# A two-layer graph network: four gathers of every 128 by single rows, with offsets multiplied once

## The chip, the cores and the metric

The kernel runs on one core of a Trainium2 chip (trn2). The metric is device time in microseconds, the median over runs of the whole kernel. Engines are named as the profile names them: PE is TensorE, PEld its weight loads, DVE is VectorE, ACT is ScalarE, POOL is GpSimd and SP is SyncE. A "q" behind an engine's name (SPq, ACTq, POOLq) is that engine's sequencer, which waits, computes addresses in registers and issues DMAs. Every engine runs its own instructions in order and waits for the others on semaphores.

## The reference

12,500 nodes have 64 features each; 400,000 edges, sorted by destination, have a source, a destination and 32 attributes. Two layers follow each other, each ahead of a residual addition:

```python
# layer 0
x_t = mlp2(h)                                  # per node, h = relu(layernorm(x))
e_t = leaky_relu(edge_attr @ W1e + b1e, 0.1) @ W2e + b2e
msgs = x_t[src] * e_t * dp_scale
out  = h + segment_sum(msgs, dst) * res_w      # then a layer norm with gamma, beta
# layer 1, h again normed and relu'd
edge = concat([h[dst], h[src] - h[dst]])
out  = segment_max(relu(edge @ W1 + b1) @ W2 + b2, dst)
```

So each layer must fetch one row of 64 floats (256 bytes) for each of the 400,000 edges, from a table in HBM, at the place `src[e]`.

## The kernel before

**Tiles.** The sorted edges are cut into two streams, which run side by side, one in the upper and one in the lower half of the partitions. A tile is 512 edges of each stream; there are 391 tiles (`ST`) in a layer. Within a tile the 1,024 edges are 8 columns (`HT`) of 128: a gather fetches one column, that is 128 rows, one into each partition.

**Rounds.** `supertiles` lays out the tiles for each engine: the first 16 tiles (round 0) written out, rounds 1 to 22 as a loop of 16 tiles (`U`), then round 23 and 7 tiles more written out (`FULL` = 24, `TAIL` = 7). `m` is the tile's place in its round, `i` the round.

**A tile of layer 0.** POOL issues the 8 gathers (`gather`, L396 to L408) from `node_table` by the indices in `idx_sb`; each is one indirect DMA, whose descriptors POOL writes. PE turns the landed rows over (L707, four transposes, semaphore `xT_done`); DVE multiplies them by the edges' transformed attributes (L968), copies the indices of the tile after next (`copy_idx`, L939), runs the segmented sum as a scan (L978) and prepares a histogram of destinations (L950, L961). The edge MLP runs one tile ahead: PE (L734) into `bank[0]`, ACT adds the bias into `hid_sb` (L551), DVE applies the leaky ReLU in place, both of its inputs being `hid_sb` in SBUF (`leaky`, L887), PE (L740), ACT (L557). ACT also copies the scanned rows out (L496), stores them (L501), loads the masks and attributes, and writes one tile's worth of zeros (256 KB) to `first_rows` (L570). POOL's gathers for tile t may be issued when the indices of t are copied and PE has turned over tile t-2.

**Layer 1** has the same frame with `node_table1`: POOL's gathers, PE's transposes, DVE's addition (L1091) and two scans (L1084, L1103), ACT's ReLU (L629), and no zero-fill and no histogram. Between the layers stands a stage on the nodes; its first step gathers from `scan_rows`, and it scatters rows into the zeroed `first_rows`.

**Rows without POOL.** One column (the last, 128 rows) of three tiles of every round is not gathered by POOL. `X_AT = (7, 11, 15)` are their places in the round. SP fetches the rows of m = 7 and m = 15, ACT those of m = 11: they load source numbers from `row_idx` into registers (32 at a time on SP, 8 or 12 on ACT; L329) and issue one DMA of 256 bytes for each (L334 on SP, L529 on ACT). `ACT_STEPS` deals ACT's 128 rows out over 14 tiles. SP takes up a block of 128 rows as soon as the same slot of the round before has been turned over (`used`, L326), so it may run up to a round ahead of PE. The three tiles have buffers of their own (`got_x`, in `sq_sb` and `same_sb`), and in round 0 only m = 15 is helped in this way. That makes 24 + 23 + 23 = 70 columns in a layer that POOL leaves out, of 391 x 8 = 3,128.

Of the kernel before, what the change touches and what calls it, by code (L numbers as in the profile page):

```python
# [8 lines left out]
U32 = mybir.dt.uint32  # L9
ALU = mybir.AluOpType  # L10
# [3 lines left out]
P = 128  # L14
SC = 512
# [4 lines left out]
U = 16  # L20
ROWS_PER_LOAD = 32
# [12 lines left out]
def build(nc, x, src_streams, dst, attr_streams, W1n, b1n, W2n, b2n, W1e, b1e, W2e, b2e,  # L34
# [19 lines left out]
    PLAIN_ODD = [m for m in range(1, U, 2) if m not in X_AT]  # L54
    assert P % ROWS_PER_LOAD == 0 and TAIL <= X_AT[0] and FULL >= 3 and U == 16 and SE // HC < P - 1
# [9 lines left out]
    first_rows = nc.dram_tensor("first_rows", (2 * SE + P * NC, D), F32, kind="Internal").ap()  # L65
    seg_rows = nc.dram_tensor("seg_rows", (2, SE), BF16, kind="Internal").ap()

    with ExitStack() as ctx:
# [67 lines left out]
        b1e_sb = sb("b1e_sb", [P, 1])  # L136
        b2e_sb = sb("b2e_sb", [P, 1])
# [9 lines left out]
        got_x = [sq_sb[:, 0:SC], same_sb[:, 0:2 * SC].bitcast(F32), sq_sb[:, SC:2 * SC]]  # L147
        row_idx = [sb(f"row_idx{i}", [1, P], I32) for i in range(3)]
# [29 lines left out]
        got_x_in, row_idx_in, rows_in = sems("got_x_in", 3), sems("row_idx_in", 3), [sems(f"rows_in{b}") for b in range(3)]  # L178
        hid_lin = sem("hid_lin")
# [13 lines left out]
        got1_x_in, row1_idx_in, rows1_in = sems("got1_x_in", 3), sems("row1_idx_in", 3), [sems(f"rows1_in{b}") for b in range(3)]  # L193
# [25 lines left out]
        def gathered_into(k, m):
            return got_x[X_AT.index(m)] if m in X_AT else got_sb[k]  # L220

        def gather_landed(landed, landed_x, k, m):
            return landed_x[X_AT.index(m)] if m in X_AT else landed[k]

        def gather_count(u, k, i, m):

            if m in X_AT[:-1]:
                return i * ((HT - 1) * 16) + HT * 16
            if m == X_AT[-1]:
                return i * ((HT - 1) * 16) + (HT - 1) * 16  # L230
            if k:
                return i * (len(PLAIN_ODD) * HT * 16) + (PLAIN_ODD.index(m) + 1) * HT * 16
            return u * (HT * 16) + HT * 16

        def rows_count(i, m):

            return i * (P // 2 * 16) + (P // 2 * 16 if m == X_AT[-1] else 0)
# [34 lines left out]
        def _(sp):  # L272
# [45 lines left out]
            def fetch_row_idx(i, b, landed):  # L318
                sp.dma_start(row_idx[b][:, :], hw_src[bass.ds(i * 3 + b, 1), :]).then_inc(landed[b], 16)

            def fetch_rows(i, b, table, idx_landed, used, landed, more):

                sp.wait_ge(idx_landed[b], i * 16 + (16 if b == 2 else 0))
                sp.nop(nofuse=True)
                if since(i, 1):
                    sp.wait_ge(used, (i - 1) * U + X_AT[b] + 1)  # L326
                sp.nop(nofuse=True)
                for q in range(P // ROWS_PER_LOAD):
                    _, vals = nc.values_load_multi_w_load_instructions(  # L329
                        row_idx[b][0:1, q * ROWS_PER_LOAD:(q + 1) * ROWS_PER_LOAD], engines=[mybir.EngineType.SP],  # L330
                        min_val=0, max_val=N - 1, skip_runtime_bounds_check_because="an edge's source is a node")
# [845 lines left out]
```

## Time and profile before

| | us |
|---|---|
| median of 3 runs | 8229.49 (8226.95 to 8230.4) |
| the profiled execution | 8240.98 |
| its span, first to last instruction | 8239.2 |
| POOL busy | 6123.2 (74% of the span) |
| PE busy | 4855.1 (59%) |
| DVE busy | 3481.2 (42%) |
| ACT busy | 1767.1 (21%) |

How to read it: the profile is one execution. The share of a busy engine says little by itself. A gather shows POOL busy for some 0.95 us, and then 0.30 us of "issue" in which nothing is waited for, so a POOL that never waits looks three quarters busy. SP has no busy time at all in the table, since issuing DMAs isn't counted; its work is seen in the timeline of its queue and in the time it waits. The profile's page divides the span into 40 slices: slices 1 to 19 are layer 0 (POOL at 7 tenths, DVE at 4 or 5), slice 20 and 21 the stage on the nodes, the rest layer 1 (POOL at 7 tenths, DVE at 3).

### The profile page before, as it was taken

To read this page: it belongs to the slowest core of one execution; us is meant where nothing else is said; L and a number is where in the kernel's file an instruction comes from. 1 tells how busy PE (TensorE), PEld (TensorE's weight loads), DVE (VectorE), ACT (ScalarE), POOL (GpSimd) and SP (SyncE) were. 2 spreads that over 40 slices of the span, in tenths; PEclk is the share of its full clock that TensorE was granted. 3 is DMA by queue.
4 is the path that set the end of the run, shared out by engine and by line. 5 is a ranking of instruction groups with operands and counts; after the bars stand their busy time and mean duration, and the time that the engine had idled before them with its cause. 6 is when DMAs were issued, how large, how long until landed. Compare 5 with 4: busy or idle time off the path is not lost.

```text
span 8239.2 us, 126160 instructions
## 1 busy us (share of the span) xinstructions
PE 4855.1 (59%) x15268; PEld 2549.4 (31%) x15268; DVE 3481.2 (42%) x4599; ACT 1767.1 (21%) x2882; POOL 6123.2 (74%) x6432
## 2 busy tenths in 40 slices
PE   6666666666666666666335555555555555555551
PEld 4333333333333333333212222322232222223330
DVE  5545455454544554554623333333333333333333
ACT  2111111111111111111112222222222222222220
POOL 3777777777777777777777777777777777777776
PEclk9665566656666656556555555555555555555555
DMA  3333333333333333333213333333333333333332
GB/s 83 95 94 95 95 94 95 94 95 95 95 92 94 95 95 94 95 94 93 56 52 80 83 81 81 81 82 81 81 81 83 82 83 81 81 81 81 81 81 52
DMA packets 508226, 702.18 MB, mean 85 GB/s; under 512 B 174860, under 2 KB 176692, under 8 KB 507192
## 3 DMA queue, kind: packets, MB, share of 16 engines
q10 hardware_dynamic: 272070, 464.66, 16.4%
q0 software_dynamic: 205312, 210.65, 14.8%
q1 hardware_dynamic: 30066, 20.29, 0.9%
q14 instruction: 753, 6.17, 0.2%
q8 instruction: 25, 0.41, 0.0%
HBM read 373.81 MB, written 321.17 MB: 84 GB/s over the span
## 4 chain that ended last, share of the span: by engine, by line
POOL 51%; issue 22%; DMA 13%; PE 9%; DVE 4%; POOLq 0%; ACT 0%; ACTq 0%; DVEq 0%; SPq 0%
POOL got_sb L406 41%; DMA got_sb<-node_table,idx_sb 10%; PE psum L707 8%; POOL sq_sb L406 6%; POOL same_sb L406 3%; DMA sq_sb<-node_table,idx_sb 2%; DVE msg_sb L968 2%; POOL agg_sb L434 1%; DMA same_sb<-node_table,idx_sb 1%; POOL first_rows L427 1%; PE psum L685 0%; DVE idx_sb L939 0%; PE psum L674 0%; PE psum L703 0%; DVE h_sb L877 0%
## 5 line engine op out<-in xcount | busy, mean ns | idle before, releaser
L406 POOL DMA_INDIRECT got_sb<-node_table,idx_sb x5104 | 4854.4, 951 | 1679.1 <-issue 1445.5
L707 PE MATMUL psum<-ident,got_sb 128*128 128x128 f32 x2552 | 710.9, 434 | 2305.7 <-DMA got_sb<-node_table,idx_sb 2305.7
L707 PEld LDWEIGHTS psum<-ident,got_sb 128*128 128x128 f32 x2552 | 456.1, 217 | 2852.5 <-DMA got_sb<-node_table,idx_sb 2720.9
L1084 DVE TENSOR_TENSOR_SCAN held_sb<-psum,held_sb,eT_sb 128x512 f32<-128x512 f32 x390 | 500.1, 1282 | 1353.7 <-ACT eT_sb L623 1353.7
L496 ACT ACTIVATE rows_sb<-psum 128x512 f32<-128x512 f32 x782 | 460.0, 588 | 2310.3 <-PE psum L707 2021.9
L968 DVE TENSOR_TENSOR msg_sb<-eT_sb,psum 128x512 f32<-128x512 f32 x391 | 268.8, 687 | 1604.9 <-PE psum L707 1596.5
L707 PE MATMUL psum<-ident,run_sb 128*128 128x128 f32 x3128 | 827.1, 420 | 3.4 <-DVE run_sb L1103 2.1
L406 POOL DMA_INDIRECT sq_sb<-node_table,idx_sb x674 | 640.4, 950 | 205.4 <-issue 196.6
L843 PE MATMUL psum<-act_sb,W_sb 128*128 128x512 f32 x782 | 752.0, 1065 | 22.3 <-ACT act_sb L629 22.2
L1091 DVE TENSOR_TENSOR hid_sb<-held_sb,psum 128x512 f32<-128x512 f32 x391 | 268.8, 687 | 1162.1 <-PE psum L707 1162.1
L740 PE MATMUL psum<-hid_sb,W2e_sb 128*128 128x512 f32 x782 | 727.5, 1034 | 11.2 <-DVE hid_sb L887 11.2
L629 ACT ACTIVATE act_sb<-hid_sb 128x512 f32<-128x512 f32 x391 | 246.0, 629 | 2073.3 <-DVE hid_sb L1091 1904.4
L707 PEld LDWEIGHTS psum<-ident,run_sb 128*128 128x128 f32 x3128 | 676.7, 229 | 5.4 <-DVE run_sb L1103 3.7
L734 PE MATMUL psum<-attr_sb,W1e_sb 64*128 64x512 f32 x782 | 618.5, 880 | 0.7 <-DVE agg_sb L895 0.7
L703 PE MATMUL psum<-seg_sb,sel 3*128 3x512 bf16 x782 | 428.2, 548 | 250.6 <-DMA seg_sb<-seg_rows 249.2
L978 DVE TENSOR_TENSOR_SCAN run_sb<-psum,run_sb,msg_sb 128x512 f32<-128x512 f32 x390 | 500.3, 1283 | 5.4 <-PE psum L707 3.0
L1103 DVE TENSOR_TENSOR_SCAN run_sb<-psum,run_sb,msg_sb 128x512 f32<-128x512 f32 x390 | 491.3, 1260 | 10.4 <-ACT msg_sb L641 9.7
L707 PE MATMUL psum<-ident,held_in 128*128 128x128 f32 x1564 | 435.7, 434 | 84.7 <-DMA held_in<-first_rows 84.7
L950 DVE TENSOR_TENSOR hot_hi<-psum,hi_sb 128x1000 bf16<-128x1000 f32 x391 | 465.8, 1191 | 0.0
L887 DVE SCALAR_TENSOR_TENSOR hid_sb<-hid_sb 128x512 f32<-128x512 f32 x391 | 271.0, 693 | 330.0 <-ACT hid_sb L551 328.6
L557 ACT ACTIVATE eT_sb<-psum,b2e_sb 128x512 f32<-128x512 f32 x391 | 268.7, 687 | 650.5 <-PE psum L740 524.2
L707 PEld LDWEIGHTS psum<-ident,held_in 128*128 128x128 f32 x1564 | 279.2, 216 | 411.3 <-issue 326.3
(148 smaller groups left out, 4499.6 us busy)
## 6 DMA issues: line engine op xcount, KB each, us to landing
scan_rows<-rows_sb ACTq DMA_DIRECT2D x782, 256.0 KB
sq_sb<-node_table SPq DMA_DIRECT2D x12032, 0.2 KB
first_rows<-zeros ACTq DMA_DIRECT2D x391, 256.0 KB
held_in<-first_rows ACTq DMA_DIRECT2D x391, 256.0 KB
same_sb<-node_table ACTq DMA_DIRECT2D x5888, 0.2 KB
got_sb<-node_table,idx_sb POOLq DMA_INDIRECT x5104
attr_sb<-in_attr_streams ACTq DMA_DIRECT2D x391, 128.0 KB
seg_sb<-seg_rows ACTq DMA_DIRECT2D x782, 2.0 KB
```

The lines of the kernel that those rows point to most:

```text
L406: pool.indirect_dma_start(gathered_into(k, m)[:, c * D:(c + 1) * D], None, table, bass.IndirectOffsetOnAxis(ap=idx_sb[k][:, s * J + j:s * ...
L496: act.activation(rows_sb[k][:, :], bank[6][:, :], ACT.Copy).then_inc(ready, 1)
L703: return pe.matmul(bank[b][:, :], sel[:, :, :].rearrange("r s d -> r (s d)"), seg_sb[k][:, :], start=True, stop=True)
L707: last = pe.transpose(bank[b][:, j * P:(j + 1) * P], rows(j), ident[:, :])
L734: pe.matmul(bank[0][:, :], W1e_sb[:, :], attr_sb[k][:, :], start=True, stop=True).then_inc(hid_mm, 1)
L740: pe.matmul(bank[1][:, :], W2e_sb[:, :], hid_sb[:, :], start=True, stop=True).then_inc(e_mm, 1)
L843: pe.matmul(bank[5][:, :], W2_sb[:, :], act_sb[:, :], start=True, stop=True).then_inc(m_mm, 1)
L950: V.tensor_tensor(out_t[:, 0:n, :], iota_ps[:, 0:width].unsqueeze(1).broadcast_to((P, n, width)), col[:, bass.ds(t * HT, n)].unsqueeze(2). ...
L968: V.tensor_tensor(msg_sb[:, :].rearrange("f (p j) -> f p j", j=J), eT_sb[:, :].rearrange("f (p j) -> f p j", j=J), edge_order(bank[2 + k]) ...
L978: V.tensor_tensor_scan(run_sb[k][:, :], bank[4][:, :], msg_sb[:, :], start, ALU.mult, ALU.add).then_inc(run_done, 1)
L1084: V.tensor_tensor_scan(held_sb[k][:, :], bank[0][:, :], aT_sb[:, :], start, ALU.mult, ALU.add).then_inc(held_done, 1)
L1103: V.tensor_tensor_scan(run_sb[k][:, :], bank[1][:, :], msg_sb[:, :], start, ALU.min, ALU.max).then_inc(run1_done, 1)
```

## The change

1. **Four columns of every round.** `X_AT` becomes (3, 7, 11, 15), in rounds 1 to 23; round 0 and the tail are gathered by POOL in full. POOL leaves out 4 x 23 = 92 columns of a layer.
2. **Who fetches.** SP takes 128, 128 and 96 rows of the first three blocks (`SP_SHARES`), ACT the 128 of the fourth and the last 32 of the third (`ACT_SHARES`): 352 and 160 rows of a round, where it was 256 and 128. `ACT_STEPS` now has rows in all 16 tiles.
3. **Offsets.** `hw_src` is loaded once, DVE multiplies it by 256 (the bytes of a row), and it is stored as `row_offsets`. The registers hold byte offsets, and the row DMAs read 256 one-byte elements from a table seen as bytes, so no multiplication stands ahead of each of them.
4. **Where rows land.** All gathers go into `got_sb` again, except the last two columns of the four helped tiles, which go into slots of `agg_sb` (not otherwise used during the layers), with one block of 128 columns for each of the four. SP's index rows lie there too.
5. **Zero-fill.** It moves from ACT (256 KB in each tile) to SP: the first 16 tiles and the tail as five DMAs before the first fetch, then four of 1 MB in a round, between SP's blocks.
6. **The leaky ReLU of layer 0.** ACT now writes 0.1 (x + b) into `hid_sb`, and DVE takes the larger of that and x + b, with x read from PSUM (`bank[0]`), where it took the product and the maximum of one SBUF tile.

```diff
+X_AT = (3, 7, 11, 15)
...
-    X_AT = (7, 11, 15)
-    ACT_X = 1
-    ACT_STEPS = {12: (0, 12), 13: (12, 8), 14: (20, 8), 15: (28, 12), 0: (40, 8), 1: (48, 8), 2: (56, 12), 3: (68, 8), 4: (76, 8),
-                 5: (84, 12), 6: (96, 8), 7: (104, 8), 8: (112, 8), 9: (120, 8)}
+    SP_SHARES = [(0, 0, P), (1, 0, P), (2, 0, 96)]
+    ACT_SHARES = [(3, 0, P), (2, 96, P)]
+    ACT_STEPS = {0: (0, 0, 12), 1: (0, 12, 8), 2: (0, 20, 12), 3: (0, 32, 8), 4: (0, 40, 12), 5: (0, 52, 8), 6: (0, 60, 12),
+                 7: (0, 72, 8), 8: (0, 80, 8), 9: (0, 88, 12), 10: (0, 100, 8), 11: (0, 108, 12), 12: (0, 120, 8),
+                 13: (1, 0, 8), 14: (1, 8, 12), 15: (1, 20, 12)}
...
-        got_x = [sq_sb[:, 0:SC], same_sb[:, 0:2 * SC].bitcast(F32), sq_sb[:, SC:2 * SC]]
+        last_block = [agg_sb[:, b * 2 * D:(b + 1) * 2 * D] for b in range(NB)]
...
         def by_rows(i, m):
-            return m in X_AT and (m == X_AT[-1] or since(i, 1))
+            return m in X_AT and (not isinstance(i, int) or 1 <= i < FULL)
+        def gathered_into(k, m, c):
+            return last_block[X_AT.index(m)][:, (c - HT + 2) * D:(c - HT + 3) * D] if m in X_AT and c >= HT - 2 else got_sb[k][:, c * D:(c + 1) * D]
...
+            sp.wait_ge(offsets_scaled, 1)
+            sp.dma_start(row_offsets, offsets_sb[:, :]).then_inc(offsets_stored, 16)
             sp.wait_ge(prep_step, 2)
...
                     for r in range(ROWS_PER_LOAD):
-                        p = q * ROWS_PER_LOAD + r
-                        sp.dma_start(got_x[b][p:p + 1, (HT - 1) * D:HT * D], table[bass.ds(vals[r], 1), :]).then_inc(landed[b][p * 2 // P], 16)
+                        p = p0 + q + r
+                        sp.dma_start(last_block[b][p:p + 1, D:2 * D].bitcast(U8), table_bytes[:, bass.ds(vals[r], ROW_BYTES)]).then_inc(landed[b][p * 2 // P], 16)
...
+            def zero_fill(t, n):
+                rows = first_rows[bass.ds(t * (2 * SC), n * 2 * SC), :].rearrange("(p e j) d -> p e (j d)", p=P, e=n)
+                sp.dma_start(rows, zeros[:, :].unsqueeze(1).broadcast_to((P, n, SC))).then_inc(zeroed, 16)
...
                 with sp.Fori(1, FULL - 1) as i:
-                    fetch_rows(i, 0, table, idx_landed, used, landed, True)
-                    fetch_rows(i, 2, table, idx_landed, used, landed, True)
+                    for n in range(len(SP_SHARES)):
+                        fetch_rows(i, n, table_bytes, idx_landed, used, landed, True)
+                        beside(i, n)
...
-                act.activation(hid_sb[:, :], bank[0][:, :], ACT.Identity, bias=b1e_sb[:, :]).then_inc(hid_lin, 1)
+                act.activation(hid_sb[:, :], bank[0][:, :], ACT.Identity, bias=b1e_slope[:, :], scale=SLOPE).then_inc(hid_lin, 1)
...
-                act.dma_start(tile_rows(first_rows, t), zeros[:, :]).then_inc(zeroed, 16)
...
             def edge_hid(t, u, k):
                 pe.wait_ge(attr_in[k], u * 16 + 16)
                 if since(t, 1):
-                    pe.wait_ge(hid_lin, t)
+                    pe.wait_ge(hid_ready, t)
...
                 dve.wait_ge(hid_lin, t + 1)
-                leaky(hid_sb, hid_ready)
+                V.scalar_tensor_tensor(hid_sb[:, :], bank[0][:, :], b1e_sb[:, :], hid_sb[:, :], ALU.add, ALU.max).then_inc(hid_ready, 1)
```

The order of instructions at two places. First SP's queue in the loop of layer 0, at the seam between two blocks, in the kernel before. `row_idx` are the source numbers, `sq_sb` the buffer of the helped tile; the last two rows (ISA is the multiplication) stand there 32 times over behind each load.

```order
L319 ISA
L319 DMA row_idx<-in_hw_src 1x128
L323 REGISTER_ALU
L326 REGISTER_ALU
L329 TENSOR_LOAD row_idx
L334 ISA
L334 DMA sq_sb<-node_table 1x64
```

The same seam in the changed kernel, with `agg_sb` in the place of both buffers:

```order
L330 ISA
L330 DMA agg_sb<-row_offsets 1x128
L351 ISA
L351 DMA first_rows<-zeros 512x1x512
L337 REGISTER_ALU
L340 TENSOR_LOAD agg_sb
L345 DMA agg_sb<-node_table 1x256 x32
```

The ISA ahead of each row's DMA is gone, and a zero-fill of 1 MB with an address computation stands between the blocks (two of them behind the third block). There are three blocks in a round (4, 4 and 3 loads) where there were two (4 and 4).

Second, POOL's gathers in the loop, three tiles in a row around a helped one (m = 6 to 8) in the kernel before:

```order
L398 REGISTER_ALU
L406 DMA got_sb<-node_table,idx_sb 128x64 x8
L398 REGISTER_ALU
L406 DMA sq_sb<-node_table,idx_sb 128x64 x7
L398 REGISTER_ALU
L406 DMA got_sb<-node_table,idx_sb 128x64 x8
```

And in the changed kernel, at m = 2 to 4:

```order
L428 REGISTER_ALU
L434 DMA got_sb<-node_table,idx_sb 128x64 x8
L428 REGISTER_ALU
L434 DMA got_sb<-node_table,idx_sb 128x64 x6
L434 DMA agg_sb<-node_table,idx_sb 128x64
L428 REGISTER_ALU
L434 DMA got_sb<-node_table,idx_sb 128x64 x8
```

A helped tile has 7 gathers as before, the seventh into `agg_sb`; in the loop it comes at m = 3, 7, 11 and 15, where m = 3 had 8 gathers.

## Rows read from the trace of the kernel before

**Rows 1.** The page: busy time by engine, and the chain that ended last by engine.

```profile
PE 4855.1 (59%) x15268; PEld 2549.4 (31%) x15268; DVE 3481.2 (42%) x4599; ACT 1767.1 (21%) x2882; POOL 6123.2 (74%) x6432
POOL 51%; issue 22%; DMA 13%; PE 9%; DVE 4%; POOLq 0%; ACT 0%; ACTq 0%; DVEq 0%; SPq 0%
```

**Rows 2.** Timeline, POOL: start us, us, engine, line, operation [idle before <-releaser].

```profile
1107.34 0.94 POOL L406 DMA_INDIRECT got_sb<-node_table,idx_sb  x1 [0.30 <-issue]
1108.59 0.94 POOL L406 DMA_INDIRECT got_sb<-node_table,idx_sb  x1 [0.30 <-issue]
...
1112.34 0.95 POOL L406 DMA_INDIRECT got_sb<-node_table,idx_sb  x1 [0.30 <-issue]
```

**Rows 3.** Line L406 (the gathers) in source order: landing times.

```profile
DMA to landing us min/median/max: 2.3/2.5/3.5
```

**Rows 4.** Timeline, DVE and PE, around the same gathers.

```profile
1103.00 0.29 DVE L939 COPY idx_sb<-idx_all 128x8 int32 x1
...
1107.67 0.69 DVE L887 SCALAR_TENSOR_TENSOR hid_sb<-hid_sb 128x512 f32<-128x512 f32 x1 [1.06 <-ACT hid_sb L551]
1112.21 0.69 DVE L968 TENSOR_TENSOR msg_sb<-eT_sb,psum 128x512 f32<-128x512 f32 x1 [3.85 <-PE psum L707]
...
1111.06 1.11 PE L707 MATMUL psum<-ident,got_sb 128*128 128x128 f32 x4 [2.55 <-DMA got_sb<-node_table,idx_sb]
```

**Rows 5.** Windows, L406 alone, layer 0 and layer 1: POOL busy (x), PEclk, DMA, GB/s.

```profile
146.00:3760.00 3614.00, 2738.86 (x2870) 0.61 0.35 94
4301.00:8100.00 3799.00, 2855.44 (x3023) 0.54 0.32 81
```

**Rows 6.** Timeline, DVE and POOL, early in layer 0.

```profile
262.18 0.69 DVE L887 SCALAR_TENSOR_TENSOR hid_sb<-hid_sb 128x512 f32<-128x512 f32 x1 [0.57 <-ACT hid_sb L551]
...
262.50 1.19 POOL L406 DMA_INDIRECT got_sb<-node_table,idx_sb  x1 [0.30 <-issue]
```

**Rows 7.** Lines L334 and L329 (SP's row fetches): duration ns min/median/max, first and last start us.

```profile
L334 SPq FUSED_REGOPS  x12032: 37/37/51, 134.3 to 7916.7; - x198
L334 SPq MOVE sq_sb<-node_table x12032: 29/29/38, 134.4 to 7916.8; - x198
L334 SPq DMA_DIRECT2D sq_sb<-node_table x12032: 224/225/372, 134.4 to 7916.9; - x198
...
L329 SPq TENSOR_LOAD <-row_idx x376: 2027/2122/3066, 132.2 to 7901.5; - x188
```

**Rows 8.** Timeline of SP's queue over one round of layer 0.

```profile
1006.39 60.45 SPq L334 DMA_DIRECT2D sq_sb<-node_table  x128
...
1084.91 59.93 SPq L334 DMA_DIRECT2D sq_sb<-node_table  x128
...
1163.44 1.54 SPq L334 DMA_DIRECT2D sq_sb<-node_table  x4
```

**Rows 9.** Waits of SP's queue: line <- releaser: us in total, times, longest.

```profile
SPq L327 <- PE psum L707: 1355.8, 92, 100.2
```

**Rows 10.** Line L570, the zero-fill on ACT's queue.

```profile
L570 ACTq DMA_DIRECT2D first_rows<-zeros x391: 338/385/607, 139.2 to 3990.4; - x196
L570 ACTq FUSED_REGOPS  x352: 46/51/51, 310.0 to 3762.8; - x176
```

**Rows 11.** Timeline of SP's queue at the start.

```profile
0.82 5.11 SPq L277 DMA_DIRECT2D x_sb<-in_x  x10
...
6.38 0.28 SPq L280 DMA_DIRECT2D prev_sb<-in_dst  x1
6.70 13.96 SPq L281 DMA_DIRECT2D idx_all<-in_src_streams  x1
```

**Rows 12.** Timeline of ACT and its queue, a tile with 12 rows.

```profile
1106.95 0.69 ACT L551 ACTIVATE hid_sb<-psum,b1e_sb 128x512 f32<-128x512 f32 x1 [0.70 <-PE psum L734]
...
1109.07 5.08 ACTq L529 DMA_DIRECT2D same_sb<-node_table  x12
...
1117.09 0.68 ACT L551 ACTIVATE hid_sb<-psum,b1e_sb 128x512 f32<-128x512 f32 x1
```

More of the change, by code:

```diff
@@ L49, in build @@
     FULL, TAIL = ST // U, ST % U
-    X_AT = (7, 11, 15)
-    ACT_X = 1
-    ACT_STEPS = {12: (0, 12), 13: (12, 8), 14: (20, 8), 15: (28, 12), 0: (40, 8), 1: (48, 8), 2: (56, 12), 3: (68, 8), 4: (76, 8),
-                 5: (84, 12), 6: (96, 8), 7: (104, 8), 8: (112, 8), 9: (120, 8)}
-    PLAIN_ODD = [m for m in range(1, U, 2) if m not in X_AT]
-    assert P % ROWS_PER_LOAD == 0 and TAIL <= X_AT[0] and FULL >= 3 and U == 16 and SE // HC < P - 1
+    NB = len(X_AT)
+    HALF_ROWS = P // 2 * 16
+    ROW_BYTES = 4 * D
+    SP_SHARES = [(0, 0, P), (1, 0, P), (2, 0, 96)]
[3 more added lines that the diff above has]
+                 13: (1, 0, 8), 14: (1, 8, 12), 15: (1, 20, 12)}
+    ACT_INDEX_AT = {13: 0, 0: 1}
+    ZERO_TILES = U // NB
+    assert P % ROWS_PER_LOAD == 0 and FULL * NB <= P and 0 < TAIL and FULL >= 3 and U == 16 and SE // HC < P - 1
     H_LAST = HC - HT * (ST - 1)
@@ L177, in build @@
         zeroed = sem("zeroed")
-        got_x_in, row_idx_in, rows_in = sems("got_x_in", 3), sems("row_idx_in", 3), [sems(f"rows_in{b}") for b in range(3)]
-        hid_lin = sem("hid_lin")
+        rows_in = [sems(f"rows_in{b}") for b in range(NB)]
+        sp_idx_in, act_idx_in = sems("sp_idx_in", len(SP_SHARES)), sems("act_idx_in", len(ACT_SHARES))
+        offsets_in, offsets_scaled, offsets_stored = sem("offsets_in"), sem("offsets_scaled"), sem("offsets_stored")
+        hid_lin, slope_ready = sem("hid_lin"), sem("slope_ready")
         hid_mm, hid_ready, e_mm, e_ready, mask_done = [sem(s) for s in ("hid_mm", "hid_ready", "e_mm", "e_ready", "mask_done")]
@@ L215, in by_rows @@
         def by_rows(i, m):
-            return m in X_AT and (m == X_AT[-1] or since(i, 1))
[L219 to L223, printed above, removed]
-        def gather_count(u, k, i, m):
[L227 to L237, printed above, removed]
+            return m in X_AT and (not isinstance(i, int) or 1 <= i < FULL)
+        def gathered_into(k, m, c):
+            return last_block[X_AT.index(m)][:, (c - HT + 2) * D:(c - HT + 3) * D] if m in X_AT and c >= HT - 2 else got_sb[k][:, c * D:(c + 1) * D]
+        def gather_count(u, k, i, m):
+            full = u * (HT * 16) + HT * 16
+            if k == 0 or (isinstance(i, int) and i == 0):
+                return full
+            if isinstance(i, int) and i == FULL:
+                return full - (FULL - 1) * (NB * 16)
+            return i * (U // 2 * HT * 16 - NB * 16) + (m // 2 + 1) * (HT * 16) + NB * 16 - sum(x <= m for x in X_AT) * 16
         def blocks(t, c0, n=CH):
@@ L324, in fetch_rows @@
+            def fetch_rows(i, n, table_bytes, idx_landed, used, landed, more):
+                b, p0, p1 = SP_SHARES[n]
+                sp.wait_ge(idx_landed[n], i * 16)
                 sp.nop(nofuse=True)
-                if since(i, 1):
-                    sp.wait_ge(used, (i - 1) * U + X_AT[b] + 1)
+                sp.wait_ge(used, (i - 1) * U + X_AT[b] + 1)
                 sp.nop(nofuse=True)
-                for q in range(P // ROWS_PER_LOAD):
+                for q in range(0, p1 - p0, ROWS_PER_LOAD):
@@ L349, in _, with zero_beside @@
+            def zero_beside(i, n):
+                zero_round(i, n)
+                if n == len(SP_SHARES) - 1:
+                    zero_round(i, n + 1)
+            sp.wait_ge(pool_const, 1)
+            for n in range(NB):
+                zero_round(0, n)
+            zero_fill(FULL * U, TAIL)
+            sp.wait_ge(offsets_stored, 16)
             sp.wait_ge(table_stored, 32 * NCH)
-            all_rows(node_table, row_idx_in, xT_done, rows_in)
+            all_rows(node_table, sp_idx_in, xT_done, rows_in, zero_beside)
@@ L400, in gather @@
                     pool.wait_ge(used, t - 1)
-                if m == X_AT[ACT_X] and not since(i, 1):
-                    pool.wait_ge(same_stored, 64)
                 pool.nop(nofuse=True)
```

107 lines of the change are left out of this document (62 added, 45 removed).

## The prediction

> **What bounds the kernel now.** I read the chain that ended last first. Its largest part is POOL, with 51%, and 22% more is "issue", time in which nothing is waited for [rows 1]. The timeline of POOL shows what that issue is: the gathers start 1.25 us apart, 0.94 us of work and 0.30 us of issue, and none waits for another engine [rows 2]. So the kernel lasts as long as POOL has gathers. The 13% DMA and 9% PE of the chain are steps by which it crosses from one gather to another through a landing, transposes and a copy of indices; that path has slack. The gather that starts at 1107.34 is the last of its tile: it ends at 1108.28, lands 2.5 us later (the median) and PE takes it up at 1111.06 [rows 2 to 4]. So the one at 1108.59 is the first of the next tile, and the indices it needs were there at 1103.29 [rows 4], 5.3 us before. Helped tiles are the shortest, so the 5.3 us is about the least that POOL has in hand.
>
> I then compared POOL in the two layers. The mean gather takes 2738.86/2870 = 954.3 ns in layer 0 and 2855.44/3023 = 944.6 ns in layer 1 [rows 5]. The timeline shows where the 9.7 ns come from. The gather at 262.50 took 1.19 us instead of 0.94; it began while DVE's leaky ReLU ran (262.18 to 262.87) [rows 6]. A gather that was already under way when L887 began (1107.34 against 1107.67) took 0.94, and one that began during the multiplication L968, with one input in SBUF and one in PSUM, took 0.95 [rows 2, 4]. So a gather that begins during an operation with both inputs in SBUF loses some 0.25 us.
>
> **The change, part by part.** I make the sum against the profiled execution, 8240.98 us with 8239.2 of span; it is 11.5 us above the median of 8229.49, and I take the differences over to the median as they are.
>
> *Gathers.* POOL leaves out 4 columns in rounds 1 to 23, that is 92 of a layer, where it left out 70. That is 22 fewer in each layer, 44 in all, at 1.25 us from start to start [rows 2]: 55.0 us less, all of it on the chain.
>
> *Leaky ReLU.* DVE's operation gets x from PSUM and keeps one input in SBUF, as L968 has, which delays no gather [rows 2, 4]. If the delays go, layer 0 gets (954.3 - 944.6) ns x 2,870 = 28 us shorter [rows 5]. If they stay, nothing. I take 28, since L968 is the nearest row. The new wait of PE, `hid_ready` in the place of `hid_lin`, was met already by the second matmul of the same edges; nothing for it. On DVE the operation takes about as long as before (0.69 us for L887 and for L968 [rows 4]).
>
> The Trainium skill, "SBUF — State Buffer", section "Who interferes with whom", has it that a DVE instruction with two SBUF inputs contends with a GpSimd instruction that reads SBUF, and that the second to be issued is blocked entirely; the section before adds about 115 ns behind the end of DVE's. By that the gather at 262.50 would have lost 0.37 + 0.115 = 0.49 us; it lost 0.25 [rows 6]. The direction agrees and the size doesn't: scaled by that, the gain would be an estimated 56 us and not 28. The trace has the size.
>
> *SP.* This is the critical cost. SP's round is now 157.05 us (1006.39 to 1163.44) with two blocks of 128 rows [rows 8], and it waits 1355.8/92 = 14.7 us before each [rows 9]. So a block keeps it busy for 157.05/2 - 14.7 = 63.8 us. The changed kernel gives it 352 rows of a round. At the present price that is 63.8 x 352/128 = 175 us, more than the 155.0 us that POOL needs for 124 gathers at 1.25. All depends on what the multiplication costs. 127 steps, three register loads of 2.12 and the last DMA make 59.93 us [rows 7, 8]: (59.93 - 6.37 - 0.23)/127 = 0.42 us a row. The three instructions of a row take 37 + 29 + 225 = 291 ns [rows 7], which leaves 129 ns, or 43 for each, between them. Leaving out the FUSED_REGOPS saves 37 + 43 = 80 ns, or 37 at the least, if the 43 stay. I take 80, since the gap goes with an instruction. Then a block of 128 costs 63.8 - 10.2 = 53.6 us. One of 96 costs three quarters of it and of the rest the same, about 40.5. Together 147.7. Four zero-fills in layer 0 cost 385 + 51 + 29 + 3 x 43 = 594 ns each [rows 7, 10], 2.4 us. That makes 150.1 us in layer 0 and 147.7 in layer 1, against 155.0: SP fits, with 5 and 7 us to spare, which is 14 ns a row in layer 0 (4.9/352). By the lower saving it doesn't (165 and 163). Whether a DMA of 256 one-byte elements is issued in the 225 ns of one with 64 floats is not shown. Between a gain of the move's 29 ns and a cost like the zero-fill's 385 [rows 10], I take 225, the same bytes to one partition.
>
> *ACT.* Its rows go from 8 to 10 a tile, each cheaper by the same instruction, and the zero-fill of 0.39 + 0.04 goes. A tile with 12 rows lasted 1106.95 to 1117.09 = 10.1 us, of which 5.08 were the rows [rows 12]; now it would be 10.1 - 12 x 0.08 - 0.43 = 8.7. The tiles of 8.75 us have 8 rows. ACT keeps up; if it saved nothing at all, its mean tile (10 rows) would last some 10.1 - 0.43 - 2 x 0.42 = 8.8, against POOL's 9.7.
>
> *Start.* One multiplication of 96 x 128 on DVE, one small store and five zero-fills of 5.75 MB in front of SP's first fetch. SP's rows are needed only in round 1, 150 us later. The fills share the DMA engines with the first gathers; I put that at nothing, with the 5.3 us of slack as cover, and at 5 us without it.
>
> The sum is 55.0 + 28.0 = 83 us less: 8240.98 - 83 = 8158 by the profile's execution, **8146.5** by the median.
>
> **The rivals.**
>
> *A. SP becomes the bound (slower).* The point from which it decides is 155.0 us of SP's queue in a round. If the multiplication saves only its 37 ns, SP needs 165.2 and 162.8 us, that is 10.2 and 7.8 more than POOL, 18 x 23 = 414 us in the 23 rounds of both layers: 8146.5 + 414 = 8560. For it speaks that the margin is 3% and that idle gaps behind instructions can have other causes; against it, that the rows show an even 43 ns between all three. *A'*, the same through a full queue: `idx_all` was issued in 13.96 us, behind 12 other DMAs, one of them with 127 pieces [rows 11], so SP can be held by what it has issued before. Should each fill hold SP 4 us, layer 0 needs 150 + 16 = 166 us, 11 x 23 = 253 more: 8400. Against it: ten DMAs of 3.2 MB were issued in 5.11 us without a stall [rows 11], and a fill is 1 MB.
>
> [...]
>
> *B. The delays of the gathers stay*, since the other input is still in SBUF: 8229.5 - 55 = 8174.5. L968 speaks against it.
>
> *C. SP a little late.* Each us over 155 in both layers costs 46 us. At 156 to 156.5 it is 8190 to 8215, still below the kernel before.
>
> **How the numbers follow.** My forecast has a chance of 0.74, B 0.08, C 0.06, A and A' 0.12. The forecast's own range is 8135 to 8160. The range for 8 in 10 takes in B and the lower half of C, and the lower end the case in which the start or ACT's shorter tiles give back a few us that the sum doesn't hold: 8130 to 8200. What a measurement of this kernel can tell from no change is about 0.2%, 16 us. Faster has 0.74 + 0.08 and most of C, 0.87; the same 0.02; slower 0.11.
>
> **What would show it.** 6,072 gathers of `node_table` where there were 6,116; both layers with the same mean gather near 945 ns; 155.0 us from one round to the next in both layers; the rows on SP some 0.34 us apart, and SP's queue still waiting for PE's transposes, some 5 us a round. The prediction is wrong if PE waits for DMAs from SP's queue at helped tiles, if POOL shows idle times above 0.3 us, if a row's DMA takes much over 225 ns, or if a fill holds SP.

## The result and the profile after

| | before | changed |
|---|---|---|
| median, us | 8228.58 (4 runs, 8226.95 to 8230.4) | 8147.9 (4 runs, 8147.34 to 8148.72) |
| the profiled execution, us | 8240.98 | 8148.72 |
| its span, us | 8239.2 | 8146.6 |

The ratio is 0.9901, with a 95% interval from 0.9887 to 0.9915. The gain of 80.7 us stands against a forecast of 83, and 8147.9 against 8146.5. The two profiled executions lie further apart, 92.3 us, since that of before was 12.4 us above the median and that of the changed kernel 0.8. A second measurement of the same kernel, beside the last experiment below, gave 8147.29 us (8146.97 to 8147.35), ratio 0.99 (0.9884 to 0.9917).

First the page of the changed kernel: POOL and the chain by engine, and the largest group.

```profile
PE 4848.9 (60%) x15268; PEld 2553.7 (31%) x15268; DVE 3491.0 (43%) x4600; ACT 1769.5 (22%) x2883; POOL 6042.7 (74%) x6388
...
POOL 46%; issue 22%; DMA 16%; PE 10%; DVE 4%; ACTq 1%; ACT 0%; POOLq 0%; DVEq 0%; SPq 0%
...
L434 POOL DMA_INDIRECT got_sb<-node_table,idx_sb x5868 | 5543.0, 945 | 1912.8 <-issue 1651.2
```

POOL has 6,388 operations where it had 6,432 [rows 1], the 44 gathers fewer. The bound is the same: POOL and issue are 68% of the chain (73% before), and SP's queue has 0% of it, as before.

Then the gathers alone in the same parts of the two layers (POOL busy, count, granted clock, DMA share, GB/s), to be read against [rows 5].

```profile
146.00:3717.00 3571.00, 2698.59 (x2860) 0.62 0.34 96
4255.00:8000.00 3745.00, 2818.72 (x2988) 0.54 0.32 82
```

The mean gather in layer 0 is 2698.59/2860 = 943.6 ns, where it was 954.3; in layer 1 it is 943.3 ns, where it was 944.6. The layers are now alike.

Now SP. Its lines (duration ns min/median/max, first and last start in us): the DMAs of the rows L345, the register loads L340, the fills L351.

```profile
L345 SPq DMA_DIRECT2D agg_sb<-node_table x16192: 201/224/504, 176.9 to 7787.3; - x200
...
L340 SPq TENSOR_LOAD <-agg_sb x506: 2023/2134/4831, 174.8 to 7774.7; - x169
...
L351 SPq DMA_DIRECT2D first_rows<-zeros x97: 541/569/1663, 129.2 to 3734.4; - x97
L351 SPq FUSED_REGOPS  x88: 46/60/60, 225.8 to 3581.9; - x88
```

And SP's timeline (start us, us, engine, line, operation, count): the start, a round of layer 0, a round of layer 1.

```profile
129.21 6.98 SPq L351 DMA_DIRECT2D first_rows<-zeros  x5
136.30 7.52 SPq L330 DMA_DIRECT2D agg_sb<-row_offsets  x3
176.91 13.26 SPq L345 DMA_DIRECT2D agg_sb<-node_table  x33
...
1016.37 48.51 SPq L345 DMA_DIRECT2D agg_sb<-node_table  x128
1065.08 0.22 SPq L330 DMA_DIRECT2D agg_sb<-row_offsets  x1
1065.50 0.57 SPq L351 DMA_DIRECT2D first_rows<-zeros  x1
1070.46 35.14 SPq L345 DMA_DIRECT2D agg_sb<-node_table  x96
...
1106.22 1.31 SPq L351 DMA_DIRECT2D first_rows<-zeros  x2
1115.79 48.91 SPq L345 DMA_DIRECT2D agg_sb<-node_table  x128
...
1270.55 48.70 SPq L345 DMA_DIRECT2D agg_sb<-node_table  x128
...
5016.42 48.75 SPq L345 DMA_DIRECT2D agg_sb<-node_table  x128
...
5171.68 48.70 SPq L345 DMA_DIRECT2D agg_sb<-node_table  x128
```

A block of 128 rows takes 48.5 to 48.9 us, where it took 59.93 [rows 8]: 11.0 to 11.4 us less in 127 steps, about 89 ns each. From one round to the next it is 1270.55 - 1115.79 = 154.76 us in layer 0 and 5171.68 - 5016.42 = 155.26 in this round of layer 1; over 22 rounds of the trace SP's first block comes every 155.1 us in layer 0 and every 155.0 in layer 1, the rounds behind the first few every 154.6 and 154.8. SP's waits in each layer (us in total, times, longest) say how near it was to being late.

```profile
SPq L338 <- PE psum L741: 37.0, 5, 24.7
SPq L338 <- PE psum L741: 222.6, 22, 14.4
```

In layer 0, the first of the two, SP waits five times in all, once for 24.7 us ahead of the loop; the other four make 12.3 us, and between 500 and 3500 us it waits once, for 0.8. In layer 1 it waits 22 times, 10.1 us a round. So SP needs 155.1 - 12.3/22, about 154.6 us, in layer 0 and 155.0 - 10.1 = 144.9 in layer 1. The prediction had 150.1 and 147.7. The number for the whole came out, that of the one engine that could have spoiled it didn't: of the margin of 4.9 us in layer 0 some 0.3 was left.

### The profile page after: what moved, and what is told of

It reads as the page before. It is cut to its first block, busy times and chain, and to the rows that moved or that the text cites. A ratio compares the mean times of both kernels' runs of the same rounds, so it can differ in the third digit from the quotient of the medians.

```text
span 8146.6 us, 119733 instructions
## 1 busy us (share of the span) xinstructions
PE 4848.9 (60%) x15268; PEld 2553.7 (31%) x15268; DVE 3491.0 (43%) x4600; ACT 1769.5 (22%) x2883; POOL 6042.7 (74%) x6388
## 4 chain that ended last, share of the span: by engine, by line
POOL 46%; issue 22%; DMA 16%; PE 10%; DVE 4%; ACTq 1%; ACT 0%; POOLq 0%; DVEq 0%; SPq 0%
POOL got_sb L434 43%; DMA got_sb<-node_table,idx_sb 10%; PE psum L741 9%; DMA agg_sb<-node_table,idx_sb 5%; DVE msg_sb L1005 2%; POOL agg_sb L462 1%; POOL first_rows L455 1%; POOL agg_sb L434 1%; ACTq L562 1%; PE psum L719 1%; DVE idx_sb L976 0%; PE psum L708 0%; ACTq L557 0%; DMA seg_sb<-seg_rows 0%; DVE h_sb L911 0%
## 5 line engine op out<-in xcount | busy, mean ns | idle before, releaser
L434 POOL DMA_INDIRECT got_sb<-node_table,idx_sb x5868 | 5543.0, 945 | 1912.8 <-issue 1651.2
L741 PE MATMUL psum<-ident,got_sb 128*128 128x128 f32 x2934 | 820.7, 431 | 2447.7 <-DMA got_sb<-node_table,idx_sb 1894.9
L741 PEld LDWEIGHTS psum<-ident,got_sb 128*128 128x128 f32 x2934 | 513.5, 214 | 3114.8 <-DMA got_sb<-node_table,idx_sb 2264.4
L768 PE MATMUL psum<-attr_sb,W1e_sb 64*128 64x512 f32 x782 | 601.5, 858 | 0.7 <-DVE agg_sb L929 0.7
L992 DVE SCALAR_TENSOR_TENSOR hid_sb<-psum,b1e_sb,hid_sb 128x512 f32<-128x512 f32 x391 | 293.2, 750 | 346.8 <-ACT hid_sb L584 341.3
L657 ACT ACTIVATE eT_sb<-psum 128x512 f32<-128x512 f32 x391 | 233.4, 597 | 747.1 <-PE psum L741 606.3
L987 DVE TENSOR_TENSOR hot_lo<-psum,lo_sb 128x800 bf16<-128x800 f32 x391 | 383.2, 980 | 0.0
```

The costliest lines, as they stand in the source:

```text
L434: pool.indirect_dma_start(gathered_into(k, m, c), None, table, bass.IndirectOffsetOnAxis(ap=idx_sb[k][:, s * J + j:s * J + j + 1].bitcast( ...
L741: last = pe.transpose(bank[b][:, j * P:(j + 1) * P], rows(j), ident[:, :])
L768: pe.matmul(bank[0][:, :], W1e_sb[:, :], attr_sb[k][:, :], start=True, stop=True).then_inc(hid_mm, 1)
L987: V.tensor_tensor(out_t[:, 0:n, :], iota_ps[:, 0:width].unsqueeze(1).broadcast_to((P, n, width)), col[:, bass.ds(t * HT, n)].unsqueeze(2). ...
```

## Theories and experiments

Three theories, each with its rival. Theory 1: the gain is the 44 gathers (55 us) and the ReLU's reading of PSUM (26 to 28 us), and nothing else of the change moves the time; the rival is that something else, ACT's queue without its fill or the new start, gives some of it. Theory 2: leaving out the multiplication is what makes the change possible, since with it SP would be the bound. Theory 3: a fill costs SP some 2.5 us and not 0.6, because its burst of 1 MB holds what SP does right behind it, the register load and the loop's branch; the rival is that the burst holds SP's queue whatever stands behind the fill. Each experiment was timed beside the kernel before on the same chip, which gave 8228.03, 8233.11 and 8227.8 us in the three groups (the first four, the next three, the last two).

### The ReLU alone, in the kernel before

```diff
-act.activation(hid_sb[:, :], bank[0][:, :], ACT.Identity, bias=b1e_sb[:, :]).then_inc(hid_lin, 1)
+act.activation(hid_sb[:, :], bank[0][:, :], ACT.Identity, bias=b1e_slope[:, :], scale=SLOPE).then_inc(hid_lin, 1)
...
-pe.wait_ge(hid_lin, t)
+pe.wait_ge(hid_ready, t)
...
-leaky(hid_sb, hid_ready)
+V.scalar_tensor_tensor(hid_sb[:, :], bank[0][:, :], b1e_sb[:, :], hid_sb[:, :], ALU.add, ALU.max).then_inc(hid_ready, 1)
```

> The kernel before with one part of the change: the leaky ReLU of layer 0 takes x from PSUM (change 6), nothing else. Theory 1 (a gather that begins while DVE reads two SBUF inputs is delayed; the rest of the gain comes from 44 fewer gathers): the mean gather of layer 0 falls from 954 to about 944.5 ns and the time by 26 to 28 us, to about 8201. Theory 2 (the gain beyond the 55 us comes from the shorter work on ACT, or from the buffers): no change here, 8228.

Measured: 8201.71 us (8200.65 to 8204.03), ratio 0.9969 (0.9957 to 0.998), 26.3 us less. The gathers of layer 0 in the same window view:

```profile
146.00:3730.00 3584.00, 2708.47 (x2871) 0.62 0.32 95
```

That is 943.4 ns, as in layer 1. The 26.3 measured here and the 55.0 counted for the gathers make 81.3 us; the whole change gave 80.7. Nothing is left for another part of the change to explain, as theory 1 had it.

The traces also show it gather by gather, from 146 us to the end of layer 0. In the kernel before, 233 gathers began while L887 ran and took 31.8 us longer than the usual 0.944 together; of the other 2,814 none took more than 13 ns longer. With the new ReLU 224 began during it, and none of them took more than 9 ns longer.

### The changed kernel with the old ReLU

The same three edits in reverse.

> The changed kernel with the leaky ReLU of before (both inputs in SBUF). Theory 1: gathers of layer 0 are delayed again, +26 to +28 us, about 8175. Theory 2: 8148.

Measured: 8187.54 us (8186.35 to 8189.0), ratio 0.9951 (0.9934 to 0.9968). That is 39.6 us above the changed kernel, and more than expected.

```profile
146.00:3720.00 3574.00, 2709.56 (x2835) 0.63 0.32 94
```

The mean gather is 955.7 ns, 12.1 more than with the new ReLU, in some 2,850 gathers 34 us. So the old ReLU costs this kernel more than it cost the kernel before (26.3 us in the experiment ahead of this one). A gather is delayed only if it begins while the ReLU runs, and by how much depends on how the two stand to each other. Here is one such pair, earlier in the layer:

```profile
260.43 0.69 DVE L921 SCALAR_TENSOR_TENSOR hid_sb<-hid_sb 128x512 f32<-128x512 f32 x1 [0.65 <-ACT hid_sb L584]
260.81 1.13 POOL L434 DMA_INDIRECT got_sb<-node_table,idx_sb  x1 [0.30 <-issue]
```

It begins 0.38 us into the ReLU and takes 1.13 us; the one of [rows 6] began 0.32 us in and took 1.19. The later it begins, the less it loses. This holds for all of them: in both traces every gather that began with 0.15 to 0.69 us of the ReLU to go lost that time less 0.12 to 0.13 us. In this kernel 188 began during the ReLU, fewer than the 233 of before, and lost 39.8 us together, since they began earlier in it. The two parts of the change are therefore not independent. All but the ReLU gives 8228.03 - 8187.54 = 40.5 us by itself and not 55, and the ReLU on top of it 39.6; the ReLU first gives 26.3 and the rest on top of it 53.8. Together they are 80.1 in either order, and the odd 13 us belong to neither alone. The delays in the two traces differ by 8 of these 13; the trace of before is one of an execution 12.4 us above its median, so the delays of a median execution are not known. So theory 1 holds as a sum, and with the new ReLU in place the rest is the 44 gathers.

### The fills back on ACT

```diff
-for n in range(NB):
-    zero_round(0, n)
-zero_fill(FULL * U, TAIL)
...
-all_rows(node_table, sp_idx_in, xT_done, rows_in, zero_beside)
+all_rows(node_table, sp_idx_in, xT_done, rows_in, lambda i, n: None)
...
+act.dma_start(tile_rows(first_rows, t), zeros[:, :]).then_inc(zeroed, 16)
```

> The changed kernel with the zero-fill back on ACT, 256 KB a tile. Theory 3 (SP's round in layer 0 is full, 154.8 us against POOL's 154.9, since each 1 MB fill holds the register load behind it until its burst is through): the time stays at 8148, POOL being the bound, but SP's round needs about 145 us and SP waits for PE's transposes about 10 us a round, as it does in layer 1; register loads are back at 2.1 us. Rival: SP is slow in layer 0 for another reason (traffic of layer 0 as a whole, ACT's rows); then SP still never waits there and its register loads stay at 4 us.

Measured: 8150.58 us (8149.69 to 8151.42), ratio 0.9907 (0.989 to 0.9923), 2.7 us above the changed kernel, which is no difference by the bound of 16 us. SP's waits in layer 0, and its register loads between 1000 and 1170 us:

```profile
SPq L338 <- PE psum L739: 236.6, 23, 42.1
...
L340 SPq TENSOR_LOAD <-agg_sb x12: 2042/2136/2700, 1004.5 to 1159.0; - x12
```

SP waits 23 times, once for 42.1 us ahead of the loop and then 8.8 us a round, and needs 155.0 - 8.8, about 146 us, near the 144.9 of layer 1. So four fills cost it some 8 to 9 us a round, over 2 each, as theory 3 had it. The time doesn't move, since 154.6 us was still under POOL's 154.9 (the pace of layer 1, where SP waits for it). It shows at the same time that ACT had room for the fill all along, and that moving it to SP brought nothing that this comparison can tell.

### The fill behind the first row of a block

```diff
 for r in range(ROWS_PER_LOAD):
...
+    if r == 0:
+        beside(i, n, q)
```

The fill is issued behind a block's first row (the second one of a round behind the first row of the next 32), so that 31 more rows stand between it and a register load, and 127 rows and three loads between it and the branch.

> The changed kernel with each 1 MB fill issued behind the first row of a block, right after a register load, where it stood right before one (and before the loop's branch). Theory 3: no register load and no branch stands in a fill's burst of 2.9 us, since 31 rows take 10 us, so SP's round in layer 0 shrinks by 8 to 10 us to about 146, and SP waits again; time 8148. Rival (a fill costs SP its issue and its place in the queue wherever it stands): the round stays at 154.8 and rows behind the fill are issued late.

Measured: 8149.1 us (8147.56 to 8151.49), ratio 0.9905 (0.9889 to 0.9922). SP's timeline of one block, its waits in layer 0, and the row DMAs between 1012.5 and 1015.5 us:

```profile
1011.73 0.25 SPq L345 DMA_DIRECT2D agg_sb<-node_table  x1
1012.21 0.56 SPq L353 DMA_DIRECT2D first_rows<-zeros  x1
1012.86 49.65 SPq L345 DMA_DIRECT2D agg_sb<-node_table  x127
...
SPq L338 <- PE psum L742: 60.0, 20, 25.6
...
L345 SPq DMA_DIRECT2D agg_sb<-node_table x4: 333/602/1031, 1012.9 to 1014.9; - x4
```

The loads are back at 2.13 us, the seams are short, and SP still waits only 60.0 us in the whole layer: its round needs 153.5 us, not 146. The time went elsewhere: the row DMAs behind a fill take up to 1.03 us instead of 0.224, for some 2 us. The rival held. A fill costs SP about 2 us wherever it stands, and theory 3 was too narrow in what it named: the burst holds whatever of SP's comes next.

It isn't only SP that is held. In the changed kernel, ACT's row DMAs during the burst of the fill at 1065.50, and right behind it:

```profile
L562 ACTq DMA_DIRECT2D agg_sb<-node_table x4: 371/440/1069, 1066.8 to 1069.0; - x4
...
L562 ACTq DMA_DIRECT2D agg_sb<-node_table x6: 234/235/236, 1070.1 to 1071.8; - x6
```

In all of layer 0, ACT's 132 row DMAs that began 1.7 to 4.3 us behind one of SP's fills have a median of 0.75 us, those away from fills 0.235. So what holds a queue is the burst in the DMA engines, whichever queue issued it. POOL's own time for a gather doesn't show it: none took more than 17 ns over 0.944 us.

### The multiplication back in front of each row

```diff
-sp.dma_start(last_block[b][p:p + 1, D:2 * D].bitcast(U8), table_bytes[:, bass.ds(vals[r], ROW_BYTES)]).then_inc(...)
+sp.dma_start(last_block[b][p:p + 1, D:2 * D], table_bytes[bass.ds(vals[r], 1), :]).then_inc(...)
...
-V.tensor_scalar(offsets_sb[:, :], offsets_sb[:, :], float(ROW_BYTES), None, ALU.mult).then_inc(offsets_scaled, 1)
+V.tensor_scalar(offsets_sb[:, :], offsets_sb[:, :], 1.0, None, ALU.mult).then_inc(offsets_scaled, 1)
```

(with `table_bytes` the table of rows of 64 floats, on SP and on ACT.)

> The changed kernel with the multiplication back in front of each row's DMA, on SP and ACT (source numbers in the registers, rows of 64 floats). SP's row took 0.408 us with it and 0.312 without, so its round grows by 352 x 0.096 = 34 us: 189 us in layer 0 and 179 in layer 1, against POOL's 155. Over 22 rounds that is 740 and 520 us, less what SP is ahead at the start of each layer (80 to 100 us): about 9230 to 9300 in all, slower than the kernel before. Rival: the multiplication is hidden behind the DMA issue on the chip, or another wait sets SP's pace: then 8150.

Measured: 9129.34 us (2 runs, 9128.92 and 9129.76 us), ratio 1.1089 (1.1069 to 1.1109). The chain by engine, the multiplication and the rows of SP, and PE's wait for SP's rows in layer 0:

```profile
SPq 66%; issue 26%; POOL 4%; DVE 2%; PE 1%; DMA 1%; ACT 0%; POOLq 0%; ACTq 0%; DVEq 0%
...
L345 SPq FUSED_REGOPS  x16192: 37/37/47, 176.6 to 8863.7; - x200
...
L345 SPq DMA_DIRECT2D agg_sb<-node_table x16192: 217/224/397, 176.7 to 8863.8; - x200
...
PE psum L741 <- DMA agg_sb<-node_table: 715.4, 33, 28.1
```

Theory 2 holds in kind: the same work with one instruction of 37 ns more per row is 981 us slower than the changed kernel and 11% slower than before. The DMA of 256 one-byte elements takes as long as that of 64 floats, 224 ns, so all of the saving is the FUSED_REGOPS and what lies around it. The size was missed: 9230 to 9300 was expected. SP's rounds are 185.2 and 175.5 us in the mean, where 189 and 179 had been put; over 22 rounds in both layers that is some 160 us less. Over POOL's 154.9 the measured rounds make 23 x (30.3 + 20.6) = 1,171 us, and measured were 981. So 190 us, some 95 in each layer, did not have to be paid. They are the lead that SP has: its rows of round 1 are issued from some 177 us on, during POOL's round 0, some 160 us long, in which no column of SP's is used. Only when that lead is used up does PE wait.

### SP with 384 rows

```diff
-SP_SHARES = [(0, 0, P), (1, 0, P), (2, 0, 96)]
-ACT_SHARES = [(3, 0, P), (2, 96, P)]
+SP_SHARES = [(0, 0, P), (1, 0, P), (2, 0, P)]
+ACT_SHARES = [(3, 0, P)]
```

> The changed kernel with 384 rows of a round on SP and 128 on ACT (352 and 160). Theory 3 (SP has nothing to spare in layer 0 and about 10 us in layer 1): 32 rows and one load more cost SP 13 us a round, so layer 0 needs 168 us a round and falls behind by 13 x 22 = 290 us less the lead of 80 to 100: some 200 us; layer 1 needs 158 and its lead of 90 us covers the 3 x 22. About 8350. Theory of the prediction (5 us to spare in layer 0, 7 in layer 1): 8.5 us late in layer 0, 187 less 90, 8240.

Measured: 8326.56 us (8325.4 and 8327.73), ratio 1.0114 (1.0095 to 1.0132). Chain by engine, PE's wait for SP's rows in layer 0, and SP's timeline in layer 1 across the loop's branch:

```profile
SPq 36%; POOL 27%; issue 21%; DMA 7%; PE 6%; DVE 2%; ACT 0%; POOLq 0%; ACTq 0%; DVEq 0%
...
PE psum L743 <- DMA agg_sb<-node_table: 348.7, 29, 19.8
...
6045.23 48.45 SPq L345 DMA_DIRECT2D agg_sb<-node_table  x128
...
6096.43 48.45 SPq L345 DMA_DIRECT2D agg_sb<-node_table  x128
6145.07 0.23 SPq L330 DMA_DIRECT2D agg_sb<-row_offsets  x1
6150.46 29.47 SPq L345 DMA_DIRECT2D agg_sb<-node_table  x77
```

32 rows more and the kernel is slower than before (about 8350 was expected). Rounds of 166.8 us in layer 0, in the mean, are 11.9 over POOL's, 23 x 11.9 = 274 us; less a lead of 95 that is 179, and 8147.9 + 179 = 8327. Rounds of 157.3 in layer 1 are 2.4 over, 55 us, and the lead hides them: from its first gather to its last, POOL's layer 1 takes 3790.8 us as in the changed kernel, and layer 0 3977.2 where it took 3796.5. Had the fills cost 0.6 us each, as the prediction had it, the round of layer 0 would have been 7.3 us shorter, 4.6 over POOL's, and this kernel by the same sum 8147.9 + 23 x 4.6 - 95, an estimated 8160 us. So this is the kernel in which the mis-sized fill costs time.

These rows also separate seam, branch and fill. Between two blocks of layer 1 without either, 6096.43 - (6045.23 + 48.45) = 2.75 us pass, 2.13 of them the register load. At the branch it is 6150.46 - (6096.43 + 48.45) = 5.58. In the changed kernel's layer 0, a seam with one fill is 1070.46 - (1016.37 + 48.51) = 5.58, and the branch with two fills 1115.79 - (1070.46 + 35.14) = 10.19. So one fill added 2.8 us and two added 4.6.

### Help from the first round on

Eight more columns by rows: three of round 0 and the first of the tail, in both layers, with round 0's rows fetched by SP (256) and ACT (128).

```diff
-return m in X_AT and (not isinstance(i, int) or 1 <= i < FULL)
+return m in X_AT and (not isinstance(i, int) or 1 <= i < FULL or (i == 0 and m > X_AT[0]) or (i == FULL and m == X_AT[0]))
```

> The changed kernel with four more columns of each layer fetched by rows: m = 7, 11, 15 of round 0 and m = 3 of the tail. SP takes the first two (it is idle there), ACT the third. If POOL is the bound: 8 gathers fewer, 10 us less, 8138. Rival: SP begins round 1 some 70 us later and has no lead left in layer 0, where its round is as long as POOL's; then PE waits for rows and the gain is lost or turns, 8140 to 8200.

Measured: 8168.62 us (8166.56 to 8176.37, 5 runs), ratio 0.9922 (0.9908 to 0.9935), 20.7 us above the changed kernel where eight gathers fewer should give 10 back. SP's timeline, and PE's wait for its rows in layer 0:

```profile
254.81 48.54 SPq L356 DMA_DIRECT2D agg_sb<-node_table  x128
...
1030.14 1.31 SPq L374 DMA_DIRECT2D first_rows<-zeros  x2
1043.20 48.30 SPq L356 DMA_DIRECT2D agg_sb<-node_table  x128
...
PE psum L776 <- DMA agg_sb<-node_table: 318.7, 39, 11.0
```

The first block of round 1 starts at 254.81 instead of 176.91: the lead is spent on round 0. With it gone, SP's round of 156.9 us in layer 0, 2.0 over POOL's, is paid for: 23 x 2.0 = 46 us less the 10 of the gathers would be 36. The execution of the trace, the slowest of the five, is 27.7 us above that of the changed kernel, so it had some 8 us of lead left. The median is 20.7 above, and no trace shows where the other 7 us went. The round is itself 2.3 us longer than in the changed kernel; that stands at the branch, where 1043.20 - (1030.14 + 1.31) = 11.75 us pass that were 8.26. SP stops twice there: behind the branch, as in the changed kernel, and again behind the first instruction of the loop.

```profile
L388 SPq FUSED_REGOPS  x1: 41/41/41, 1037.5 to 1037.5; - x1
...
L340 SPq EVENT_SEMAPHORE  x1: 17/17/17, 1040.8 to 1040.8; - x1
```

In each of the 21 rounds of layer 0 behind a taken branch, this second stop lasts 2.7 to 3.9 us and ends 1.1 to 1.5 us behind the end of a packet of the instruction queue; in layer 1 of the same kernel it is 0.05 us. So it is a second fetch of instructions. That it comes from where the loop lies in the program is likely but not shown.

### The same with the fills on ACT

If the lead was lost for want of SP's time, the fills' 8 to 9 us a round should pay it back.

```diff
-all_rows(node_table, sp_idx_in, xT_done, rows_in, zero_beside, first_in)
+all_rows(node_table, sp_idx_in, xT_done, rows_in, lambda i, n: None, first_in)
...
+act.dma_start(tile_rows(first_rows, t), zeros[:, :]).then_inc(zeroed, 16)
```

> Four more columns of a layer by rows (round 0 and the tail), and the zero-fill on ACT, 256 KB a tile. With the fill on SP those columns cost 20 us, since SP began round 1 late and its round in layer 0 (156.9 us) was longer than POOL's 154.9. Theory (SP's round in layer 0 decides): without the fill SP needs 146 to 150 us a round, catches up, and 8 gathers fewer are worth 10 us: 8138 to 8140. Rival: the loss came from round 0 itself, where PE waits for rows that SP fetches late; then PE still waits there and the time is 8150 or more.

Measured: 8138.55 us (8138.18 to 8139.47), ratio 0.989 (0.9873 to 0.9906). SP's waits in layer 0:

```profile
SPq L342 <- PE psum L774: 142.6, 16, 12.8
```

SP waits again. Against the changed kernel measured in the same group (8147.29) it is 8.7 us less, against 8 x 1.25 = 10 counted; the ranges don't touch, though the difference is under the 16 us that a comparison with the kernel before could tell. It is the fastest kernel of this study. The changed kernel itself was run again beside it:

> The changed kernel again, on the same chip and in the same rounds as the next one: 8148.

It gave the 8147.29 us named at the top.

## Why the prediction was right, and where it was not

**Gathers: right.** 44 operations of POOL fewer; 1.25 us each makes 55.0, and the whole less the ReLU's 26.3 leaves 54.4.

**Leaky ReLU: right in mechanism, in size with some luck.** 28 forecast, 26.3 measured in the kernel before; 943.6 ns in layer 0. The forecast was read from one execution of before, 12.4 us above the median, and from 2,870 of the layer's 3,058 gathers; the delays of that execution come to 31.8 us. The estimated 56 us that the rule of the Trainium skill, "SBUF — State Buffer", section "Who interferes with whom", would have made of it did not come. Rival B, that the delays stay, is out. What the prediction didn't see is that a delay grows with what is left of the ReLU, so that the worth of this edit depends on the rest: 39.6 us in the changed kernel. On DVE the operation was put at the old 0.69 us; the page of the changed kernel has 0.75, with DVE idle beside it.

```profile
L992 DVE SCALAR_TENSOR_TENSOR hid_sb<-psum,b1e_sb,hid_sb 128x512 f32<-128x512 f32 x391 | 293.2, 750 | 346.8 <-ACT hid_sb L584 341.3
```

**The price of a row: right, and a little better.** 80 ns less were taken and 89 measured. The lower bound of 37 was far off: the gap goes with the instruction. It also gave the 144.9 us in layer 1 where 147.7 was forecast.

**The fill: this step failed.** The prediction summed what a fill's own instructions would take, 0.594 us, with the 385 ns of a 256 KB fill on ACT. On SP the DMA of a 1 MB fill takes 569 and the multiplication 60, by the same count 0.79 us. Above all the sum left out what the fill does to the instruction behind it. The register load behind the fill at 1065.50 took 4.07 us, the one behind that at 1010.90 took 4.53. In that time the DMA engines were full (the window has each engine's busy time from PE to POOL, then granted clock, DMA share and GB/s):

```profile
L340 SPq TENSOR_LOAD <-agg_sb x1: 4069/4069/4069, 1066.3 to 1066.3; - x1
...
L340 SPq TENSOR_LOAD <-agg_sb x1: 4533/4533/4533, 1011.7 to 1011.7; - x1
...
1067.20:1070.20 3.00, 2.10 (x10) 2.08 (x10) 0.92 (x3) 0.00 (x0) 2.12 (x3) 0.50 1.01 369
```

1 MB at 369 GB/s is 2.8 us, and that is about what a fill costs at a seam. It is so throughout: the 46 register loads of layer 0 that stand behind a fill take 4.07 to 4.83 us, and none of the other 460 takes 3. The term was 2.4 us a round and is 154.6 - 144.9 = 9.7. Rival A' had the mechanism (a fill holds SP) and took 4 us for it. Two errors of opposite sign met: rows cheaper by 147.7 - 144.9 = 2.8 us, fills dearer by 7.3, and SP ended 0.3 us inside POOL's round instead of 4.9. That it still ended inside was luck; the lead, which the prediction did not count, would have covered some 4 us a round more. The time came out because any SP that is not over 155 us gives the same one.

At the branch the same burst meets something else. The Trainium skill, "Runtime: NRT & Kernel Launch", section "Instruction fetch mechanics", says that a taken branch whose target is outside the sequencer's window fetches it by DMA before it goes on. The trace agrees: behind the branch at 1107.7 SP's next instruction starts at 1113.3, and in between stands one packet of the instruction queue (here in the window from 1111.5 to 1112.1) among the packets of two fills.

```profile
L361 SPq COMPARE_BRANCH  x1: 54/54/54, 1107.7 to 1107.7; - x1
L361 SPq FUSED_REGOPS  x1: 41/41/41, 1113.3 to 1113.3; - x1
...
q14 instruction: 1, 0.01, 3.2%
```

The view doesn't say whose instructions a packet holds, and the run has some 700 of them. But all 42 taken branches of SP are alike: one such packet, 8 KB, comes behind the branch, and SP goes on 1.1 to 1.3 us behind the packet's end, while the two branches at the loops' ends, not taken, cost 0.05 us. In layer 1 the packet starts 1.2 us behind the branch in the mean and the stop is 2.8 us; in layer 0, with two fills ahead of it, it starts 4.2 us behind and the stop is 5.8; with the fills on ACT layer 0 has 2.6.

**Rivals A and C: their price was wrong.** "Each us over 155 costs 46 us" leaves out the lead. The two kernels in which SP is late show some 95 us in hand in each layer, so up to 95/23 = 4.1 us a round would have been free. Rival C's 156 to 156.5 us would have cost nothing, and A' (166 us in layer 0) 253 - 95 = 158 and not 253; the kernel with 384 rows is nearly that case. The prediction had the number in its text ("needed only in round 1, 150 us later") and used it for the start alone.

**Start and ACT: right.** The index rows at 136.30 were held 7.52 us behind the five fills, as `idx_all` was [rows 11], and it cost nothing. With the fills on ACT the time is the same, so neither a start with fills on SP nor ACT's tiles without them hold any of the gain.

**What was to be seen.** POOL's 44 operations, alike means in both layers and 155 us a round came. Rows 0.34 us apart came out nearer 0.33: (48.51 - 3 x 2.13 - 0.22)/127. SP's "5 us a round" of waiting was 0.6 and 10.1: this sign said which term was wrong, and the time did not. Of the signs named for a wrong prediction one came, a fill that holds SP; PE did not wait for rows of SP's.

## What to carry to other kernels

Price an issuing queue by what it does next as well: here a transfer of 1 MB held its queue's next register load, row DMAs or taken branch for about as long as its burst filled the DMA engines, and another engine's row DMAs too. Its cost is nearer bytes over bandwidth than the 0.8 us of its own instructions. When a helper runs ahead, add its lead to its margin: n rounds that are each d late cost n x d less the lead, and help given earlier spends that lead. And read the slack of the second-busiest queue after the change even when the time came out as forecast; here it was the only view that showed a term wrong by a factor of four.

## What the runs showed of the hardware beside that

- A row DMA's price on SP is 0.33 us with a move and a DMA, of which the two instructions take 253 ns; one more instruction of 37 ns costs 89, as the gap behind each counts too.
- Loading 32 registers from SBUF takes 2.13 us, and 4.1 to 4.8 behind a 1 MB fill.
- A taken branch of SP's loops (some 740 instructions each) costs 2.8 us, of which 1.1 to 1.3 lie behind the landing of a packet of instructions; behind two 1 MB fills it costs 5.8.
- A gather that begins during the DVE operation with both inputs in SBUF (0.69 us) loses what is left of it less some 0.13 us, up to 0.52; one that is already under way loses nothing. The sum over a layer was 31.8 us in one trace and 39.8 in another with the same two operations, by how they stand to each other alone.
